# Second attention: three waits of the front moved, and scores issued one head ahead of the transposed scores

## The chip, the core and the metric

The kernel runs on one core of a Trainium2 chip. Its engines run side by side and wait for one another by semaphores: TensorE (PE) multiplies matrices and transposes, VectorE (DVE), ScalarE (ACT) and GpSimd (POOL) work elementwise, and SyncE (SP) issues DMAs. The metric is device time in microseconds (us) from launch to end; lower is better.

## The reference, cut to what matters

```python
x = x + attention_a(layernorm(x)); x = x + ffn(layernorm(x))
x = x + attention_b(layernorm(x), ...)      # the part that is changed
x = x + ffn(layernorm(x))                   # x: 16 sequences of 512 tokens, 256 wide

def attention_b(x, ...):                    # 16 heads of 16 columns
    Q, K, V = projections(x)                # with biases
    scores = Q @ K.T / sqrt(16)             # per head, 512 x 512
    scores = where(causal, -1e9, scores)
    scores = scores * head_gates            # one gate per sequence and head
    attn = softmax(scores)
    return (attn @ V) @ wo.T + bo
```

## The kernel before

The program runs its stages one after another: first attention and routing, experts, the second attention (`stage_b`, tiles named `b_...`), routing and experts again. Only `stage_b` is touched. Each engine has its own instruction stream, written out by hand in the order in which it issues; semaphores (`then_inc`, `wait_ge`) tie the streams together. Nothing reorders them.

`stage_b` is a software pipeline over the 16 sequences. In `step(k)` four sequences are at work: sequence k is projected, k-1 gets its scores and row maxima, k-2 its transposed scores, exp and sums over values, and k-3 is divided, projected out and stored. Steps 3 to 15 do all four; steps 0 to 2 and 16 to 18 fill and drain the pipeline.

A full step has a front and a heads phase. In the front PE does, in this order: two small transposes of the maxima, the transposes of the normalised tokens (L2009), those of the sums of k-3 (L2015), the query and key projections (L2023), the value projections of the four token blocks (L2031, each block into one of two banks of `p_p`), the suffix sums of the values (L2042, L2045; they stand for the masked keys in the softmax), the transposes of the context (L2057), and the output projection with its bias (L2064, L2065, four blocks, again two banks of `p_p`). The other engines take the results away: DVE the projections into `qf` (L1883, L1885), a small add (L1888), the context, the residual adds `xr` (L1894); ACT the cast of the projections (L1781), the values `vw` (L1785), the suffix sums `suf` (L1790) and the transposed context into `xT` (L1795). POOL then splits the projections into three bf16 parts with three subtractions (L1710 to L1712). At the front's end DVE scales the four token blocks of the next sequence (`normalise`, L1926), from SBUF into SBUF.

In the heads phase PE works through four groups of four heads. For a head, `weights` computes transposed scores (L2117) into three banks `p_t`, and `scores` the scores (L2105) into three banks `p_s`; a mask is added to each diagonal block by one more matmul (L2118, L2106). ACT takes the exp of `p_t` into `pt` (L1804, two instructions a head), and DVE reduces `p_s` to row maxima (`maxima`, L1932, four instructions a head). Each bank is written for the next head only when its reader has finished. After a group, `sums` (L2129) multiplies the exps of its four heads with the values; DVE copies the result away (L1899, `sums_out`).

The order inside a group before the change:

```python
for g in range(GH):
    if t:
        weights(k, par, GH * j + g)
    if s:
        scores(k, par, GH * j + g)
if t:
    sums(k, par, j)
```

Of the kernel before, what the change touches and what calls it, by code (L numbers as in the profile page):

```python
# [15 lines left out]
P = 128  # L16
# [4 lines left out]
DC = D // P  # L21
# [1493 lines left out]
def stage_b(nc, x, wq, bq, wk, bk, wv, bv, wo, bo, pw1, pb1, pw2, pb2, sw1, sb1, sw2, sb2, parts, out):  # L1515
# [10 lines left out]
    with Stage(nc, "b") as st:  # L1526
# [204 lines left out]
        def _(act):  # L1731
# [38 lines left out]
            def step(k, par, proj=True, s=True, t=True, fin=True):  # L1770
                if t:
                    act.wait_ge(mt_ps, k - 1)
                    wait(act, m_in, 48 * (k - 2))
                    nc.scalar.copy(mT[:, :, :], p_p[:, 1, 0:P].bitcast(BF16).rearrange("p (a n) -> p a n", a=2)).then_inc(mt_ok, 1)
                if proj:
                    act.wait_ge(xt_ps, k + 1)
                    nc.scalar.copy(xT[:, :, :], p_t[:, 0:2, :]).then_inc(xt_ok, 1)

                    act.wait_ge(qk_ev, 4 * k + 4)
                    wait(act, parts_out, 16 * k)  # L1780
                    nc.scalar.copy(flat(qp[:, 0, :, :]), flat(qf[:, :, :])).then_inc(qk_hi, 1)  # L1781
                    wait(act, va_ok, k)
                    for i in range(BT):
                        act.wait_ge(v_ps, BT * k + i + 1)
                        nc.scalar.copy(vw[:, i, :], p_p[:, i % 2, 0:D]).then_inc(v_ev, 1)  # L1785
                if t:
                    wait(act, back_ev, BT * (k - 2))
                    for i in range(BT):
                        act.wait_ge(suf_ps, BT * (k - 2) + i + 1)
                        nc.scalar.copy(suf[:, i, :, :].rearrange("p h c -> p (h c)"), SUF[i][:, 0:HEADS * VW]).then_inc(suf_ev, 1)  # L1790
                    act.wait_ge(w_ready, k - 1)
                    nc.scalar.activation(wm[:, :, :], wm[:, :, :], ACT.Exp).then_inc(w_exp, 1)
                if fin:
                    act.wait_ge(ct_ps, k - 2)
                    nc.scalar.copy(xT[:, :, :], p_s[:, 0:2, :]).then_inc(ct_ok, 1)  # L1795
                if t:
                    for j in range(HG):
                        group = HG * (k - 2) + j
                        for g in range(GH):
                            if g == 0:  # L1800
                                act.wait_ge(pv_ps, group + 1)
                            for m, (lo, hi) in enumerate(((0, 512), (512, WIDTH))):
                                act.wait_ge(t_ps, 2 * (GH * group + g) + m + 1)
                                nc.scalar.activation(pt[:, g, lo:hi], p_t[:, :, :].rearrange("p a n -> p (a n)")[:, lo:hi], ACT.Exp).then_inc(exp_ev, 1)  # L1804
# [4 lines left out]
        def _(dve):  # L1809
# [57 lines left out]
            def step(k, par, proj=True, s=True, t=True, fin=True):  # L1867
                if fin:
                    dve.wait_ge(sw_ok, k - 2)
                    for i in range(BT):  # L1870
                        dve.wait_ge(back_ps, BT * (k - 3) + i + 1)
                        V.tensor_tensor(ob[:, i, :, :], BACK[i].rearrange("p (h c) -> p h c", c=GW)[:, :, 0:VW], suf[:, i, :, :], ALU.add).then_inc(back_ev, 1)
                    dve.wait_ge(back_ev, BT * (k - 2))
                    ch.then(V.reciprocal(rd[:, :, :].unsqueeze(3), ob[:, :, :, HD:VW]))
                    V.tensor_tensor(cx[:, :, :].rearrange("p i (h c) -> p i h c", c=HD), ob[:, :, :, 0:HD],
                                    rd[:, :, :].unsqueeze(3).to_broadcast([P, BT, HEADS, HD]), ALU.mult).then_inc(ctx_ok, 1)
                if proj:
                    wait(dve, q_parts, k)
                    for j in range(4):
                        dve.wait_ge(qk_ps, 4 * k + j + 1)  # L1880
                        src = QK[j]
                        if j < 2:
                            V.tensor_scalar(qf[:, j, :], src, bcol[:, j:j + 1], gq[:, j, bass.ds(k, 1)], ALU.add, ALU.mult).then_inc(qk_ev, 1)  # L1883
                        else:
                            V.tensor_scalar(qf[:, j, :], src, bcol[:, j:j + 1], None, ALU.add).then_inc(qk_ev, 1)  # L1885
                if t:
                    wait(dve, sw_ok, k - 2)
                    V.tensor_tensor(wm[:, :, :], mneg[:, par, :, :], ng[:, bass.ds(k - 2, 1), :].rearrange("p a h -> p h a").to_broadcast([P, HEADS, BT]), ALU.add).then_inc(w_ready, 1)  # L1888
                if fin:
                    dve.wait_ge(xr_in, 16 * (k - 2))  # L1890
                    for i in range(BT):
                        dve.wait_ge(o_ps, BT * (k - 3) + i + 1)
                        x_t = xr[:, i, :]
                        V.tensor_tensor(x_t, p_p[:, i % 2, 0:D], x_t, ALU.add).then_inc(o_ev, 1)  # L1894
                if proj and k < BATCH - 1:
                    normalise(k + 1)
                def sums_out(j):
                    dve.wait_ge(pv_ps, HG * (k - 2) + j + 2)
                    V.tensor_copy(flat(oT[:, bass.ds(j, 1), :]), p_p[:, 0, :]).then_inc(ot_ok, 1)  # L1899

                if s or t:
                    for j in range(HG - 1):
                        if s:
                            for g in range(GH):
                                maxima(k, par, GH * j + g)
                        if t:
                            sums_out(j)
                if s:
                    for g in range(GH):
                        maxima(k, par, GH * (HG - 1) + g)  # L1910
                if s:
                    dve.wait_ge(smax, H3 * k + 3)
                    wait(dve, mt_ps, k - 1)
                    m = mneg[:, 1 - par, :, :].rearrange("p h i -> p (h i)")
                    ch.then(V.tensor_copy(mpart[:, 0, :], m))
                    ch.then(V.tensor_tensor(mrest[:, 0, :], m, mpart[:, 0, :], ALU.subtract))
                    ch.then(V.tensor_copy(mpart[:, 1, :], mrest[:, 0, :]))
                    ch.then(V.tensor_tensor(mrest[:, 1, :], mrest[:, 0, :], mpart[:, 1, :], ALU.subtract))
                    V.tensor_copy(mpart[:, 2, :], mrest[:, 1, :]).then_inc(m_ok, 1)
                if t:  # L1920
                    sums_out(HG - 1)
# [23 lines left out]
        def _(pe):  # L1945
# [47 lines left out]
            def step(k, par, proj=True, s=True, t=True, fin=True):  # L1993
# [23 lines left out]
                if proj:  # L2017
# [9 lines left out]
                    for i in range(BT):  # L2027
                        if i >= 2:
                            pe.wait_ge(v_ev, BT * k + i - 1)
                        for c in range(DC):  # L2030
                            last = mm(p_p[:, i % 2, 0:D], xT[:, c, i * P:(i + 1) * P], wT[:, c, 2 * D:3 * D], start=c == 0, stop=c == DC - 1)  # L2031
                        last.then_inc(v_ps, 1)
                if t:
                    pe.wait_ge(vs_ok, k - 1)
                    for i in range(BT):
# [9 lines left out]
                            last = mm(dst, ones[:, :], behind, start=False, stop=True)  # L2045
                        last.then_inc(suf_ps, 1)
                if fin:
                    pe.wait_ge(ctx_ok, k - 2)
                    if proj:
                        pe.wait_ge(qk_ev, 4 * k + 4)  # L2050
                        pe.wait_ge(v_ev, BT * k + BT)
                    elif t:
                        pe.wait_ge(mt_ok, k - 1)
                    pe.wait_ge(back_ev, BT * (k - 2))
                    for c in range(DC):
                        for i in range(BT):
                            last = tr(p_s[:, c, i * P:(i + 1) * P], cx[:, i, c * P:(c + 1) * P], ident[:, :])  # L2057
                    last.then_inc(ct_ps, 1)
                    pe.wait_ge(ct_ok, k - 2)
                    for i in range(BT):  # L2060
                        if i >= 2:
# [9 lines left out]
                if t:  # L2071
                    pe.wait_ge(ones_in, 32)
                    pe.wait_ge(m_in, 48 * (k - 1))
                    wait(pe, suf_ev, BT * (k - 1))
                    wait(pe, o_ev, BT * (k - 2))
                    if proj:
                        pe.wait_ge(qk_ev, 4 * k + 4)
                        pe.wait_ge(v_ev, BT * k + BT)
                    else:
                        pe.wait_ge(mt_ok, k - 1)  # L2080
                elif s:
                    pe.wait_ge(qk_ev, 4 * k + 4)
                if not (s or t):
                    return
                pe.sem_inc(heads_on, 1)
                for j in range(HG):

                    for g in range(GH):
                        if t:
                            weights(k, par, GH * j + g)  # L2090
                        if s:
                            scores(k, par, GH * j + g)
                    if t:
                        sums(k, par, j)

# [25 lines left out]
            def sums(k, par, j):  # L2121

                group = HG * (k - 2) + j
                pe.wait_ge(vg_ok, group + 1)
                pe.wait_ge(ot_ok, group + 1)
                pe.wait_ge(exp_ev, 2 * GH * group + 2 * GH + 2)
# [53 lines left out]
```

## Time and profile before

| | us |
|---|---|
| median of 3 runs | 2879.46 (2874.92 to 2888.62) |
| the profiled execution | 2879.93 |
| its span, first to last instruction | 2878.2 |
| one full step of the second attention | 61.31 |

The profile is of one execution. Its rows give an instruction's start and length and, in brackets, how long its engine was idle before it and which instruction released it. Ends of matmuls are modelled. A wait for several semaphores is put down to the one that came last.

### The profile page before, as it was taken

The numbers are of one execution on the slowest core, as the hardware profiler recorded it, in microseconds if no ns is written. First come the engines' busy times: TensorE is split into PE (matmuls) and PEld (weight loads), VectorE is DVE, ScalarE is ACT, GpSimd is POOL, SyncE is SP. The second block draws the span as 40 slices with busy tenths as digits, with TensorE's granted clock in tenths as the row PEclk, the third lists the DMA queues.
The fourth block names the chain that finished last, engine by engine and source line by source line (L and its number), as shares of the span: only waits on it lengthen the run. The fifth ranks groups of instructions, "written<-read, shape, count | busy, mean of one in ns | idle before, by whom it ended". The sixth has DMA issues, their size and how long they took to land. (4 is left out here: it accounts for less than half of the span.)

```text
span 2878.2 us, 38268 instructions
## 1 busy us (share of the span) xinstructions
PE 2494.9 (87%) x14146; PEld 1572.8 (55%) x14146; DVE 1517.1 (53%) x3750; ACT 935.9 (33%) x1614; POOL 860.0 (30%) x781
## 2 busy tenths in 40 slices
PE   6888888749999996659999999999988685999998
PEld 3344444435666664325666666666655483666665
DVE  5999998942222223645666665666655262222221
ACT  4555555421101010104444444444444370101010
POOL 2556665551111111133322323322320053111111
PEclk9999998869999998859999999999999657999999
DMA  8000000013332323195556575656560462232321
GB/s 260 15 23 30 34 34 28 32 66 121 107 116 103 118 103 110 61 147 82 103 105 107 98 110 102 115 96 108 99 103 31 135 246 86 99 119 99 115 95 51
DMA packets 224166, 274.23 MB, mean 95 GB/s; under 512 B 20679, under 2 KB 203717, under 8 KB 224018
## 3 DMA queue, kind: packets, MB, share of 16 engines
q1 hardware_dynamic: 206790, 236.21, 34.4%
q0 software_dynamic: 12592, 33.26, 3.2%
q10 hardware_dynamic: 4636, 2.79, 0.3%
q8 instruction: 92, 1.51, 0.2%
q14 instruction: 56, 0.46, 0.1%
HBM read 180.04 MB, written 92.67 MB: 95 GB/s over the span
## 5 line engine op out<-in xcount | busy, mean ns | idle before, releaser
L1932 DVE TENSOR_REDUCE b_mneg<-b_p_s 128x1 f32<-128x512 f32 (+3 forms) x1024 | 416.6, 482 | 34.1 <-PE b_p_s L2106 34.1
L1804 ACT ACTIVATE b_pt<-b_p_t 128x512 f32<-128x512 f32 (+1 forms) x512 | 339.9, 703 | 287.0 <-PE b_p_t L2118 287.0
L2105 PE MATMUL b_p_s<-b_ks,b_qs 96*128 96x512 bf16 (+3 forms) x1024 | 241.6, 311 | 22.6 <-DMA b_ks<-parts 20.9
L2117 PE MATMUL b_p_t<-b_qs,b_ks 99*128 99x512 bf16 (+3 forms) x1024 | 232.1, 301 | 21.6 <-DVE b_xr L1894 13.7
L1000 PE MATMUL m_p_h<-m_xeT,m_w 128*128 128x512 f32 x512 | 224.5, 597 | 4.7 <-DMA m_w<-in_L_ffn_w 4.7
L1009 PE MATMUL m_p_y<-m_w,m_hT 128*128 128x256 f32 x1024 | 225.0, 380 | 1.6 <-issue 0.8
L1451 PE MATMUL n_p_y<-n_w,n_hT 128*128 128x256 f32 x1024 | 225.0, 380 | 1.6 <-issue 0.8
L1442 PE MATMUL n_p_h<-n_xeT,n_w 128*128 128x512 f32 x512 | 224.1, 596 | 0.9 <-DVE n_xeT L1336 0.9
L1009 PEld LDWEIGHTS m_p_y<-m_w,m_hT 128*128 128x128 f32 x1024 | 193.2, 190 | 30.9 <-issue 5.3
L1451 PEld LDWEIGHTS n_p_y<-n_w,n_hT 128*128 128x128 f32 x1024 | 193.2, 190 | 30.9 <-issue 5.3
L2106 PE MATMUL b_p_s<-b_mask_s,b_ident_b 128*128 128x128 bf16 x1024 | 192.8, 225 | 0.0
L2118 PE MATMUL b_p_t<-b_mask_t,b_ident_b 128*128 128x128 bf16 x1024 | 186.1, 220 | 0.0
L1161 POOL DMA_INDIRECT out_x<-n_ye,n_dest x64 | 63.0, 985 | 409.6 <-DVE n_ye L1351 402.9
L907 POOL DMA_INDIRECT x<-m_ye,m_dest x64 | 61.6, 962 | 412.9 <-DVE m_ye L961 412.9
L2129 PE MATMUL b_p_p<-b_pt,b_vg 128*32 128x512 f32 (+3 forms) x2048 | 156.9, 447 | 15.3 <-ACT b_pt L1804 15.3
L1710 POOL TENSOR_TENSOR b_qp<-b_qf,b_qp 128x2048 bf16<-128x2048 f32 x16 | 65.2, 4076 | 342.9 <-ACT b_qp L1781 342.9
L1717 POOL COPY b_vg<-b_va 128x272 f32<-128x272 f32 x64 | 28.1, 439 | 456.8 <-PE b_p_p L2129 456.8
L1000 PEld LDWEIGHTS m_p_h<-m_xeT,m_w 128*128 128x128 f32 x512 | 98.0, 192 | 121.9 <-issue 116.0
L1442 PEld LDWEIGHTS n_p_h<-n_xeT,n_w 128*128 128x128 f32 x512 | 97.8, 191 | 117.9 <-issue 117.1
L923 ACT ACTIVATE m_hT<-m_p_h 128x512 f32<-128x512 f32 x64 | 38.2, 597 | 372.5 <-PE m_p_h L1000 372.5
L1228 ACT ACTIVATE n_hT<-n_p_h 128x512 f32<-128x512 f32 x64 | 38.2, 597 | 368.4 <-PE n_p_h L1442 368.4
L2117 PEld LDWEIGHTS b_p_t<-b_qs,b_ks 99*128 99x128 bf16 x1024 | 99.8, 97 | 100.5 <-ACT b_pt L1804 34.9
(387 smaller groups left out, 4519.8 us busy)
## 6 DMA issues: line engine op xcount, KB each, us to landing
m_w<-in_L_ffn_w SPq DMA_DIRECT2D x32, 1024.0 KB, 8.5
n_w<-in_L_ffn_w SPq DMA_DIRECT2D x32, 1024.0 KB, 8.4
parts<-b_qp SPq DMA_DIRECT2D x16, 1536.0 KB, 6.0
b_qs<-parts SPq DMA_DIRECT2D x192, 128.0 KB, 4.6
b_ks<-parts SPq DMA_DIRECT2D x192, 128.0 KB, 7.4
rows<-a_zero SPq DMA_DIRECT2D x16, 520.0 KB, 11.5
m_xe<-rows SPq DMA_DIRECT2D x16, 520.0 KB, 3.5
n_xe<-rows SPq DMA_DIRECT2D x16, 520.0 KB, 3.6
```

The lines of the kernel that those rows point to most:

```text
L1000: last = mm(p_h[:, j % 2, :], w1_s[:, par, c, j * P:(j + 1) * P], xeT[:, c, :], start=c == 0, stop=c == DC - 1)
L1009: last = mm(p_y[:, c % 2, 0:D], hT[:, j, c * P:(c + 1) * P], w2_s[:, par, j, :], start=j == 0, stop=j == FC - 1)
L1442: last = mm(p_h[:, j % 2, :], w1_s[:, par, c, j * P:(j + 1) * P], xeT[:, c, :], start=c == 0, stop=c == DC - 1)
L1451: last = mm(p_y[:, c % 2, 0:D], hT[:, j, c * P:(c + 1) * P], w2_s[:, par, j, :], start=j == 0, stop=j == FC - 1)
L1710: ch.then(pool.tensor_tensor(flat(qp[:, 1, :, :]), flat(qf[:, :, :]), flat(qp[:, 0, :, :]), ALU.subtract))
L1804: nc.scalar.activation(pt[:, g, lo:hi], p_t[:, :, :].rearrange("p a n -> p (a n)")[:, lo:hi], ACT.Exp).then_inc(exp_ev, 1)
L1932: red = lambda i, src: V.tensor_reduce(to(i), src, AX.X, ALU.max, negate=True)
L2105: mm(p_s[:, m, lo:hi], query(i), keys(i), start=True, stop=False, skip_group_check=True)
L2106: last = mm(p_s[:, m, hi - P:hi], ident_b[:, :], mask_s[:, :], start=False, stop=True, skip_group_check=True)
L2117: mm(p_t[:, bank, lo:lo + SEQ - j * P], key(j), queries(j), start=True, stop=False, skip_group_check=True)
L2118: last = mm(p_t[:, bank, lo:lo + P], ident_b[:, :], mask_t[:, :], start=False, stop=True, skip_group_check=True)
L2129: last = mm(p_p[g * GW:(g + 1) * GW, 0, b * P:SEQ], vg[:, b, g, :], pt[:, g, SPAN[b]:SPAN[b] + SEQ - b * P], start=b == 0, stop=b == BT - ...
```

## The change

- The four copies of the values (`vw`) go from ACT to DVE, where they stand between the small add and the residual adds.
- PE transposes the context ahead of the suffix sums, no longer behind them; ACT copies it (`xT`) ahead of the suffix sums' copies.
- PE's waits for the residual adds (`o_ev`), the value copies (`v_ev`) and the maxima's copy (`mt_ok`) stand no longer ahead of the heads but ahead of the first group's `sums`.
- PE issues `scores` of head 0 first, and then, for every head h, `weights(h)` and `scores(h + 1)`. DVE's maxima follow: five heads before the first `sums_out`, then four, four and three.

The core of the diff:

```diff
 ACT
-                    wait(act, va_ok, k)
-                    for i in range(BT):
-                        act.wait_ge(v_ps, BT * k + i + 1)
-                        nc.scalar.copy(vw[:, i, :], p_p[:, i % 2, 0:D]).then_inc(v_ev, 1)
+                if fin:
+                    act.wait_ge(ct_ps, k - 2)
+                    nc.scalar.copy(xT[:, :, :], p_s[:, 0:2, :]).then_inc(ct_ok, 1)
...
-                if fin:
-                    act.wait_ge(ct_ps, k - 2)
-                    nc.scalar.copy(xT[:, :, :], p_s[:, 0:2, :]).then_inc(ct_ok, 1)
 DVE
+                if proj:
+                    wait(dve, va_ok, k)
+                    for i in range(BT):
+                        dve.wait_ge(v_ps, BT * k + i + 1)
+                        V.tensor_copy(vw[:, i, :], p_p[:, i % 2, 0:D]).then_inc(v_ev, 1)
...
+                for j in range(HG):
+                    if s:
+                        for h in range(GH * j + min(j, 1), min(GH * j + GH + 1, HEADS)):
+                            maxima(k, par, h)
+                    if t and j < HG - 1:
+                        sums_out(j)
 PE
+                if fin:
+                    pe.wait_ge(ctx_ok, k - 2)
...
+                            last = tr(p_s[:, c, i * P:(i + 1) * P], cx[:, i, c * P:(c + 1) * P], ident[:, :])
+                    last.then_inc(ct_ps, 1)
...
-                    wait(pe, o_ev, BT * (k - 2))
...
+                if s:
+                    scores(k, par, 0)
                 for j in range(HG):
-
-                    for g in range(GH):
+                    for h in range(GH * j, GH * j + GH):
                         if t:
-                            weights(k, par, GH * j + g)
-                        if s:
-                            scores(k, par, GH * j + g)
+                            weights(k, par, h)
+                        if s and h + 1 < HEADS:
+                            scores(k, par, h + 1)
...
+                if j == 0:
+                    wait(pe, o_ev, BT * (k - 2))
+                    pe.wait_ge(v_ev, BT * min(k + 1, BATCH))
+                    pe.wait_ge(mt_ok, k - 1)
```

PE, from the value projections to the output projection, before (`b_cx` is the context, `b_after` and `b_ones` belong to the suffix sums):

```order
L2031 MATMUL b_p_p<-b_wT,b_xT 128x256 x8
L2042 MATMUL b_p_s<-b_va,b_after 128x272
L2045 MATMUL b_p_s<-b_vs,b_ones 128x272
...
L2042 MATMUL b_p_t<-b_va,b_after 128x272
L2057 MATMUL b_p_s<-b_ident,b_cx 128x128 x8
L2064 MATMUL b_p_p<-b_wT,b_xT 128x256 x2
```

And the same place in the changed kernel:

```order
L2028 MATMUL b_p_p<-b_wT,b_xT 128x256 x8
L2037 MATMUL b_p_s<-b_ident,b_cx 128x128 x8
L2048 MATMUL b_p_s<-b_va,b_after 128x272
L2051 MATMUL b_p_s<-b_vs,b_ones 128x272
...
L2048 MATMUL b_p_t<-b_va,b_after 128x272
L2063 MATMUL b_p_p<-b_wT,b_xT 128x256 x2
```

The eight transposes of the context moved from behind the suffix sums to ahead of them.

PE where the heads begin, before: the last bias of the output projection, the transposed scores of head 0 (`b_p_t`), then its scores (`b_p_s`):

```order
L2065 MATMUL b_p_p<-b_bias,b_ones_b 128x256
L2117 MATMUL b_p_t<-b_qs,b_ks 128x512
L2118 MATMUL b_p_t<-b_mask_t,b_ident_b 128x128
...
L2105 MATMUL b_p_s<-b_ks,b_qs 128x512
L2106 MATMUL b_p_s<-b_mask_s,b_ident_b 128x128
```

And in the changed kernel:

```order
L2064 MATMUL b_p_p<-b_bias,b_ones_b 128x256
L2101 MATMUL b_p_s<-b_ks,b_qs 128x512
L2102 MATMUL b_p_s<-b_mask_s,b_ident_b 128x128
...
L2113 MATMUL b_p_t<-b_qs,b_ks 128x512
L2114 MATMUL b_p_t<-b_mask_t,b_ident_b 128x128
```

The scores of head 0 moved ahead of its transposed scores, and all later scores with them.

DVE, one step from the small add (`b_wm`) to the second copy of sums (`b_oT`), before:

```order
L1888 TENSOR_TENSOR b_wm<-b_mneg,b_ng 128x64
L1894 TENSOR_TENSOR b_xr<-b_p_p,b_xr 128x256 x4
L1926 TENSOR_SCALAR b_stg<-b_xb,b_mean,b_rstd 128x256 x4
L1932 TENSOR_REDUCE b_mneg<-b_p_s 128x1 x16
L1899 COPY b_oT<-b_p_p 128x512
L1932 TENSOR_REDUCE b_mneg<-b_p_s 128x1 x16
L1899 COPY b_oT<-b_p_p 128x512
```

And in the changed kernel:

```order
L1884 TENSOR_TENSOR b_wm<-b_mneg,b_ng 128x64
L1889 COPY b_vw<-b_p_p 128x256 x4
L1895 TENSOR_TENSOR b_xr<-b_p_p,b_xr 128x256 x4
L1923 TENSOR_SCALAR b_stg<-b_xb,b_mean,b_rstd 128x256 x4
L1929 TENSOR_REDUCE b_mneg<-b_p_s 128x1 x20
L1900 COPY b_oT<-b_p_p 128x512
L1929 TENSOR_REDUCE b_mneg<-b_p_s 128x1 x16
L1900 COPY b_oT<-b_p_p 128x512
```

Four copies of the values came in ahead of the residual adds, and the first run of reductions grew from four heads (16) to five (20).

## Rows read from the trace of the kernel before

**Rows 1.** Timeline of PE, two step starts: start us, length, instruction, count.
```profile
1716.95 0.28 PE L1999 MATMUL b_p_p<-b_ident_b,b_mpart 128*128 128x128 bf16 x2
...
1778.26 0.28 PE L1999 MATMUL b_p_p<-b_ident_b,b_mpart 128*128 128x128 bf16 x2
```
**Rows 2.** Busy time by engine, heads of one step: PE, PEld, DVE, ACT, POOL, PEclk.
```profile
1742.00:1778.00 36.00, 35.20 (x380) 22.14 (x384) 30.05 (x76) 21.27 (x32) 7.47 (x8) 1.00 0.55 114
```
**Rows 3.** Timeline of PE, front of the same step; in brackets its idle time before.
```profile
1729.77 1.99 PE L2031 MATMUL b_p_p<-b_wT,b_xT 128*128 128x256 f32 x8 [1.32 <-ACT b_vw L1785]
1731.60 0.62 PE L2042 MATMUL b_p_s<-b_va,b_after 128*128 128x272 f32 x2
...
1734.81 1.04 PE L2057 MATMUL b_p_s<-b_ident,b_cx 128*128 128x128 f32 x8
1736.95 1.13 PE L2064 MATMUL b_p_p<-b_wT,b_xT 128*128 128x256 f32 x4 [1.10 <-ACT b_xT L1795]
...
1739.00 1.03 PE L2064 MATMUL b_p_p<-b_wT,b_xT 128*128 128x256 f32 x4
...
1740.84 0.27 PE L2065 MATMUL b_p_p<-b_bias,b_ones_b 128*128 128x256 bf16 x1
1742.05 0.38 PE L2117 MATMUL b_p_t<-b_qs,b_ks 99*128 99x512 bf16 x1 [0.93 <-DVE b_xr L1894]
```
**Rows 4.** Timeline of DVE, the same step.
```profile
1738.30 0.42 DVE L1894 TENSOR_TENSOR b_xr<-b_p_p,b_xr 128x256 f32<-128x256 f32 x1 [10.65 <-PE b_p_p L2065]
...
1741.15 0.42 DVE L1894 TENSOR_TENSOR b_xr<-b_p_p,b_xr 128x256 f32<-128x256 f32 x1 [0.55 <-PE b_p_p L2065]
1741.49 1.63 DVE L1926 TENSOR_SCALAR b_stg<-b_xb,b_mean,b_rstd 128x256 f32<-128x256 f32 x4
...
1743.31 6.50 DVE L1932 TENSOR_REDUCE b_mneg<-b_p_s 128x1 f32<-128x512 f32 x16 [0.18 <-PE b_p_s L2106]
```
**Rows 5.** Timeline of POOL, the same step: the third subtraction.
```profile
1737.84 4.07 POOL L1712 TENSOR_TENSOR b_qp<-b_qf,b_qp 128x2048 bf16<-128x2048 f32 x1
```
**Rows 6.** Timeline of PE, last head of the first group, and its sums.
```profile
1746.86 0.38 PE L2117 MATMUL b_p_t<-b_qs,b_ks 99*128 99x512 bf16 x1
...
1747.64 0.38 PE L2105 MATMUL b_p_s<-b_ks,b_qs 96*128 96x512 bf16 x1
...
1748.80 2.36 PE L2129 MATMUL b_p_p<-b_pt,b_vg 128*32 128x512 f32 x32 [0.19 <-ACT b_pt L1804]
```
**Rows 7.** Timelines of DVE and POOL in the first attention.
```profile
205.80 1.76 DVE L511 TENSOR_SCALAR a_rp<-a_tabs,a_rw 128x8 f32<-128x8 f32 x1
...
205.19 2.35 POOL L281 TENSOR_TENSOR a_pv<-a_pv 128x1024 f32<-128x1024 f32 x1 [3.84 <-ACT a_pv L377]
```
**Rows 8.** Line 511: shortest/median/longest ns, first and last start.
```profile
L511 DVE TENSOR_SCALAR a_rp<-a_tabs,a_rw x16: 230/1766/1855, 43.2 to 559.1; 128x8 f32<-128x8 f32 x16
```
**Rows 9.** Line 1926, the same columns.
```profile
L1926 DVE TENSOR_SCALAR b_stg<-b_xb,b_mean,b_rstd x64: 394/406/571, 1197.8 to 2049.3; 128x256 f32<-128x256 f32 x64
```
**Rows 10.** Groups by line and shape, DVE: busy us, mean ns, idle before.
```profile
L1932 DVE TENSOR_REDUCE b_mneg<-b_p_s 128x1 f32<-128x512 f32 x208 | 143.2, 688 | 21.6 <-PE b_p_s L2106 21.6
```
**Rows 11.** Timeline of PE, output projection of step 16.
```profile
2159.95 2.08 PE L2064 MATMUL b_p_p<-b_wT,b_xT 128*128 128x256 f32 x4 [3.10 <-DVE b_xr L1894]
...
2163.35 0.27 PE L2065 MATMUL b_p_p<-b_bias,b_ones_b 128*128 128x256 bf16 x1
```
**Rows 12.** Busy time by engine there, columns as in rows 2.
```profile
2160.00:2163.00 3.00, 3.00 (x8) 2.27 (x9) 0.64 (x2) 0.00 (x0) 0.00 (x0) 0.51 0.00 0
```
**Rows 13.** Timelines of POOL and DVE, step 2.
```profile
1306.53 4.08 POOL L1710 TENSOR_TENSOR b_qp<-b_qf,b_qp 128x2048 bf16<-128x2048 f32 x1 [55.21 <-ACT b_qp L1781]
1310.68 4.07 POOL L1711 TENSOR_TENSOR b_qf<-b_qf,b_qp 128x2048 f32<-128x2048 f32 x1
...
1314.13 0.69 DVE L1932 TENSOR_REDUCE b_mneg<-b_p_s 128x1 f32<-128x512 f32 x1 [8.19 <-PE b_p_s L2106]
```
**Rows 14.** Timeline of PE, where the heads of step 17 begin.
```profile
2214.16 0.38 PE L2117 MATMUL b_p_t<-b_qs,b_ks 99*128 99x512 bf16 x1 [0.82 <-DVE b_xr L1894]
```

More of the change, by code:

```diff
@@ L1899, in sums_out @@
                     V.tensor_copy(flat(oT[:, bass.ds(j, 1), :]), p_p[:, 0, :]).then_inc(ot_ok, 1)
-                if s or t:
-                    for j in range(HG - 1):
-                        if s:
-                            for g in range(GH):
[L1905 to L1910, printed above, removed]
+                for j in range(HG):
[4 more added lines that the diff above has]
+                        sums_out(j)
                 if s:
@@ L2032, in step @@
                         last.then_inc(v_ps, 1)
+                if fin:
+                    pe.wait_ge(ctx_ok, k - 2)
+                    if proj:
+                        pe.wait_ge(qk_ev, 4 * k + 4)
+                    pe.wait_ge(back_ev, BT * (k - 2))
+                    for c in range(DC):
+                        for i in range(BT):
+                            last = tr(p_s[:, c, i * P:(i + 1) * P], cx[:, i, c * P:(c + 1) * P], ident[:, :])
+                    last.then_inc(ct_ps, 1)
                 if t:
@@ L2047, in step @@
                 if fin:
-                    pe.wait_ge(ctx_ok, k - 2)
                     if proj:
-                        pe.wait_ge(qk_ev, 4 * k + 4)
                         pe.wait_ge(v_ev, BT * k + BT)
@@ L2053, in step @@
                         pe.wait_ge(mt_ok, k - 1)
[L2054 to L2058, printed above, removed]
                     pe.wait_ge(ct_ok, k - 2)
@@ L2074, in step @@
                     wait(pe, suf_ev, BT * (k - 1))
-                    wait(pe, o_ev, BT * (k - 2))
                     if proj:
                         pe.wait_ge(qk_ev, 4 * k + 4)
-                        pe.wait_ge(v_ev, BT * k + BT)
-                    else:
-                        pe.wait_ge(mt_ok, k - 1)
                 elif s:
@@ L2085, in step @@
                 pe.sem_inc(heads_on, 1)
+                if s:
+                    scores(k, par, 0)
                 for j in range(HG):
-                    for g in range(GH):
+                    for h in range(GH * j, GH * j + GH):
                         if t:
-                            weights(k, par, GH * j + g)
-                        if s:
-                            scores(k, par, GH * j + g)
+                            weights(k, par, h)
+                        if s and h + 1 < HEADS:
+                            scores(k, par, h + 1)
                     if t:
```

## The prediction

> **What bounds the kernel now.** The change touches the second attention alone. I read its thirteen full steps (3 to 15) in the timeline: they are alike, one every 61.31 us [rows 1], so one of them is enough. From 1742 to 1778 the same step is its heads: PE is busy 35.20 of 36.00 us at granted clock 1.00, and DVE 30.05 [rows 2]. PE is the bound there, and DVE is close behind it: sixteen reductions, four heads, take 6.50 us without a gap [rows 4], 1.62 us a head, against 0.78 us for one head's transposed scores on PE (1746.86 to 1747.64 [rows 6]) and, with the same sizes, as much for its scores. The timeline of PE ahead of the heads shows what is left to win: three idle pieces of 1.32 us (the values' copy on ACT), 1.10 us (ACT's copy of the context) and 0.93 us (DVE's last residual add), 3.35 us a step [rows 3]. The ends of matmuls are modelled late by some tenths, so from issue to issue it may be up to 0.6 us more.
>
> **The change part by part.** *The values' copies to DVE.* On ACT they stand behind a long cast. On DVE they stand behind the projections' scalings and a small add, and there DVE has nothing to do: its next row, at 1738.30, shows 10.65 us of idle time before it [rows 4]. Four copies fit there: the nearest row, an add of the same 256 columns out of PSUM, takes 0.42 us [rows 4]. If that cover were gone, each copy would hold back two matmul groups; it isn't. The new wait on va_ok is for POOL work of the step before, and only DVE's residual adds queue behind it. Gain: the 1.32 us.
>
> *The context's transposes ahead of the suffix sums.* The suffix matmuls, 3.21 us from 1731.60 to 1734.81 [rows 3], now cover ACT's copy. Gain: the 1.10 us. ACT's order follows it, and its suffix copies are not late, since the heads begin some 4 us after the last suffix sum. No DMA is moved.
>
> *The wait for the last residual add moves to the first sums.* PE's heads may begin 0.93 us earlier. Together PE is ready for the heads at about 1742.05 - 3.35 = 1738.7 us of this step.
>
> *Scores one head ahead.* The head phase now begins with the scores of head 0, then the transposed scores of head 0, then the scores of head 1. The three banks of scores hold one head, so the scores of head 1 wait for DVE's maxima of head 0. And the first sums, which stood behind four heads of scores, now stand behind five. So DVE's first reduction has become the event that sets the phase. What is DVE doing then? In its queue the maxima stand behind the residual adds and behind the four scalings of the next sequence (L1926). Before, these ended at 1743.12 and the first reduction began at 1743.31, with 0.18 us of wait for PE [rows 4]. With the front 2.42 us shorter up to the output projection, the last add moves from 1741.15 to about 1738.7 and the scalings from 1741.49 to about 1739.1.
>
> *But POOL is then in the middle of its third subtraction*, 1737.84 to 1741.91 [rows 5]. Its start hangs on ACT's cast, ahead of everything that the change moves, so it stays. In the first attention a DVE scaling from SBUF to SBUF took 1.76 us beside such a POOL operation and ended with it: 205.80 to 207.56 against 205.19 to 207.54 [rows 7]. Over all sixteen its median is 1.77 us, its shortest 0.23 [rows 8]. In the second attention the four scalings are of the same kind, and the first of them, at 1741.49 [rows 4], meets the last 0.4 us of the subtraction; their longest is 0.57 us against a median of 0.41 [rows 9]. Two readings: it is held until POOL is done, or it is slowed in proportion (0.16 us lost in 0.4 of overlap, so some 0.6 us over four scalings). I take the first: the row nearest in kind shows a wait to POOL's end.
>
> The Trainium skill, SBUF — State Buffer, section Who interferes with whom, speaks against this change: a DVE operation in a two-port mode (scalings from SBUF to SBUF can enter one) and a GpSimd operation exclude each other for a whole instruction, and the second to issue is fully blocked. The trace of the first attention agrees (1.77 us against 0.23). By that rule the sum is the one below; by proportion it would be that of the second part of rival C.
>
> *The sum for one step.* The first scaling is let go where it was before, some 0.2 us before POOL's recorded end, so the four end at 1743.1 again and the first reduction can start at about 1743.05, only 0.26 us earlier than now. From there: twelve reductions (three quarters of 6.50 us, 4.88) to 1747.93, some 0.23 for the semaphore and the last two matmuls of scores (an estimate, as these are a quarter of the 0.78), the transposed scores of head 3 0.78, and then what lies between their end and the sums today, 1748.80 - 1747.64 = 1.16 us, ACT's exp [rows 6]. First sums at 1750.1 instead of 1748.80: **1.3 us later**. The sixteen reductions end at 1749.55 and the fifth head's scores some 0.2 us after, so these are not later still. The other three groups keep their length: as many scores and transposed scores lie between two sums as before, and behind the last the exp is the gate, as now. So 3.35 us are won and given back, and 1.3 us are lost besides.
>
> *The clock.* PE issues two heads' worth (1.57 us) from 1738.7 and then waits from 1740.3 at the latest to 1743.05 + 0.69, the first reduction's length [rows 10], so 1743.8: 3.5 us, by the longer front gain 4.1. In step 16 PE sat idle for 3.10 us; after it [rows 11] the clock was granted at 0.51, 1.2 GHz for 2.4 [rows 12], and two output projections took 3.40 us (2159.95 to 2163.35) where 1739.00 to 1740.84 [rows 3] is 1.84: 1.56 us lost. From this 0.45 us of slack comes off, the reductions' 1.62 us a head against PE's 1.57 and ACT's gate behind it: 1.1 us for one such loss. Bounds: nothing, if the clock holds, and two such losses, 2.7 us. I take 1.5, nearer to one, because the new idle time is longer than the row's. A step then costs **+2.8 us**, and there are twelve with scalings (3 to 14): +33.6.
>
> *The other steps.* Step 15 scales nothing, so DVE is free: reductions from about 1739.1 by this step's clock, first sums 7.05 us on, 1746.1: -2.7. Step 2 has no residual adds; its scalings, now behind the values' copies, meet POOL's first two subtractions (1306.53 and 1310.68 [rows 13]). Two scalings may pass between them, the other two wait for the second, 1314.75. First reduction at 1315.4 against 1314.13 [rows 13], plus the 1.57 us for the fifth head: +2.8, with the clock +4.3; bounds -0.7 (all pass after the first) and +6.8 (one after each). Step 16 waits for a DMA: -0.2. Step 17 has no scores and saves its 1.10 (as in [rows 3]) and 0.82 us [rows 14]: -1.9. Sum: 33.6 - 2.7 + 4.3 - 0.2 - 1.9 = +33. The profiled execution took 2879.93 us (its span 2878.2), 0.5 us over the median: 2880 + 33 = **2913 us, 1.1% slower**.
>
> **The rivals.** *A, the forecast:* scalings held, clock lost. *B, held, but the clock stays:* 12 x 1.3 - 2.7 + 2.8 - 0.2 - 1.9 = +13.6, 2893.5 us. For it: idle pieces of 1.3 us leave the clock at 1.00 in the heads behind them [rows 2]. Against it: the idle time is more than twice that, and the row at 3.10 us lost it. *C, the scalings run beside POOL, and the change does what it says* (the other side, faster). Then the first reduction is at about 1738.65 + 0.42 + 1.63 = 1740.7, the sums 7.05 later, 1747.7: -1.1 us, by the longer front gain -1.5; with the other steps (-2.7, -0.7, -0.2, -1.9) -19 to -24, 2856 to 2861 us. Slowed in proportion: some 0.6 us less a step, 2864 to 2868. It decides at one point: whether the first scaling ends before 1740 or with POOL at about 1741.9. For it: scalings and subtractions met for only 0.4 us so far. *D, the first subtraction that it meets is the second one*, because the front shrinks more than I count: the two would have to move 0.8 us further; then two scalings pass at 1737.8 and the others wait again: as A.
>
> **How the numbers follow.** A 0.62, B 0.19, C 0.16, something slower than A 0.03 (a lost clock in the first sums too). The time is A's, 2913. A's own range is 2904 to 2930 (1.1 to 2.7 us of clock a step, step 2 between its bounds); with B, and a margin on it, the range is 2885 to 2930 and leaves C and the tail out. A difference of 0.5% (14 us) is about what this kernel's measurement can tell from none; B lies on that line. Faster 0.15, within 0.5% 0.13, slower 0.72.
>
> **What would show it.** Right: in steps 3 to 14 the three idle pieces are gone, the first scaling at about 1739.1 of the step lasts some 3 us and ends with POOL's third subtraction, the first reduction comes at 1743, PE waits 3 to 4 us behind the transposed scores of head 0, the granted clock shows drops there, and the steps are 62.6 us (B) to 65 us. Step 15 alone is shorter, about 58.6. Wrong: scalings of 0.4 us at 1739 and steps below 61 us; or idle pieces that stay in the front because DVE's value copies come late.

## The result and the profile after

The changed kernel takes 2924.85 us (median of 4 runs, 2914.47 to 2936.21); the kernel before, beside it, 2882.6. The ratio is 1.0149 with a 95% interval of 1.0100 to 1.0198: slower, as forecast, and inside the range, 12 us above the predicted 2913.

The profiled execution of after took 2936.21 us, the slowest of its four. The second attention alone went from 1147.6 us (1123.3 to 2270.9) to 1198.9 (1125.0 to 2324.0), +51.3; the remaining 5 us of difference between the two profiles lie in stages that are untouched. By its steps: 3 to 14 take 64.86 us each once settled, 42.9 us more in all than the twelve before; step 2 +9.1; step 15 -3.2; step 16 -1.2; step 17 to the end +2.4; the steps ahead of 2 +1.3.

The timeline of PE, one full step of after (start us, length; idle time before in brackets), to be laid beside [rows 3, 6]:

```profile
1685.92 0.28 PE L1996 MATMUL b_p_p<-b_ident_b,b_mpart 128*128 128x128 bf16 x2
...
1695.54 3.62 PE L2028 MATMUL b_p_p<-b_wT,b_xT 128*128 128x256 f32 x16
1698.99 1.04 PE L2037 MATMUL b_p_s<-b_ident,b_cx 128*128 128x128 f32 x8
...
1703.08 1.03 PE L2063 MATMUL b_p_p<-b_wT,b_xT 128*128 128x256 f32 x4
...
1706.97 0.38 PE L2101 MATMUL b_p_s<-b_ks,b_qs 96*128 96x512 bf16 x1
...
1708.49 0.22 PE L2114 MATMUL b_p_t<-b_mask_t,b_ident_b 128*128 128x128 bf16 x1
1712.75 0.61 PE L2101 MATMUL b_p_s<-b_ks,b_qs 96*128 96x512 bf16 x1 [4.04 <-DVE b_mneg L1929]
...
1721.32 2.36 PE L2129 MATMUL b_p_p<-b_pt,b_vg 128*32 128x512 f32 x32 [0.17 <-ACT b_pt L1800]
...
1750.78 0.28 PE L1996 MATMUL b_p_p<-b_ident_b,b_mpart 128*128 128x128 bf16 x2
```

The three idle pieces of the front are gone: the heads begin 21.05 us into the step (1706.97 - 1685.92), where they began at 25.10 (1742.05 - 1716.95). PE then computes the scores and the transposed scores of head 0 and stands still for 4.04 us, waiting for DVE's first maxima. The first sums start at 35.40 us of the step; before it was 31.85 (1748.80). What DVE and POOL do meanwhile (timelines of both, against [rows 4, 5]):

```profile
1707.17 0.42 DVE L1895 TENSOR_TENSOR b_xr<-b_p_p,b_xr 128x256 f32<-128x256 f32 x1 [0.55 <-PE b_p_p L2064]
1707.52 3.51 DVE L1923 TENSOR_SCALAR b_stg<-b_xb,b_mean,b_rstd 128x256 f32<-128x256 f32 x1
...
1712.02 3.34 DVE L1929 TENSOR_REDUCE b_mneg<-b_p_s 128x1 f32<-128x512 f32 x8
1716.62 1.73 DVE L1929 TENSOR_REDUCE b_mneg<-b_p_s 128x1 f32<-128x512 f32 x4 [1.26 <-PE b_p_s L2102]
1719.06 3.27 DVE L1929 TENSOR_REDUCE b_mneg<-b_p_s 128x1 f32<-128x512 f32 x8 [0.71 <-PE b_p_s L2102]
...
1702.65 4.08 POOL L1711 TENSOR_TENSOR b_qf<-b_qf,b_qp 128x2048 f32<-128x2048 f32 x1
1706.82 4.07 POOL L1712 TENSOR_TENSOR b_qp<-b_qf,b_qp 128x2048 bf16<-128x2048 f32 x1
```

The first scaling starts 0.70 us into POOL's third subtraction and ends with it, at 1711.03 against 1710.89. It takes 3.51 us, where the median before was 0.41 [rows 9]; over the whole kernel the 64 scalings have gone from 25.1 to 83.5 us. The first reduction starts at 26.10 us of the step, 0.26 earlier than before, though PE was ready 4.05 us earlier. The Trainium skill, SBUF — State Buffer, section Who interferes with whom, says that of a DVE operation in a two-port mode and a GpSimd one, whichever issues first has the shared ports for its whole instruction and the other is fully blocked; the trace agrees (3.51 us against 0.41).

Behind the wait DVE itself waits for PE, 1.26 and 0.71 us. The busy times of that place show why (columns as in [rows 2]; the granted clock is the third number from the right):

```profile
1707.50:1712.02 4.52, 1.21 (x14) 0.78 (x12) 4.52 (x5) 1.30 (x2) 3.81 (x2) 0.94 0.05 16
1712.02:1718.29 6.27, 5.54 (x28) 3.33 (x29) 5.01 (x13) 1.58 (x3) 0.00 (x0) 0.50 0.98 324
1718.29:1722.00 3.71, 3.54 (x38) 2.24 (x40) 3.00 (x9) 2.56 (x4) 0.00 (x0) 1.00 0.00 0
```

When PE takes up work again the clock is granted at 0.50, 1.2 GHz, until 1718.29. PE works 5.54 us there. At 2.4 GHz I reckon half of that (an estimate), so some 2.8 us are lost. The first sums come 2.24 us later than with the full clock (the order alone and the filler, below), so some 0.5 come back from slack. Before, this place ran at 1.00 [rows 2].

Step 2 (POOL, DVE and PE, against [rows 13]):

```profile
1309.29 4.08 POOL L1710 TENSOR_TENSOR b_qp<-b_qf,b_qp 128x2048 bf16<-128x2048 f32 x1 [45.16 <-ACT b_qp L1781]
1313.45 4.06 POOL L1711 TENSOR_TENSOR b_qf<-b_qf,b_qp 128x2048 f32<-128x2048 f32 x1
1317.59 4.05 POOL L1712 TENSOR_TENSOR b_qp<-b_qf,b_qp 128x2048 bf16<-128x2048 f32 x1
...
1309.98 0.42 DVE L1889 COPY b_vw<-b_p_p 128x256 f32<-128x256 f32 x1 [0.44 <-PE b_p_p L2028]
1310.33 11.90 DVE L1923 TENSOR_SCALAR b_stg<-b_xb,b_mean,b_rstd 128x256 f32<-128x256 f32 x4
1322.15 3.33 DVE L1929 TENSOR_REDUCE b_mneg<-b_p_s 128x1 f32<-128x512 f32 x8
...
1322.88 0.61 PE L2101 MATMUL b_p_s<-b_ks,b_qs 96*128 96x512 bf16 x1 [7.21 <-DVE b_mneg L1929]
```

Each of the three subtractions holds one scaling until it ends, and the four take 11.90 us. PE waits 7.21.

### The profile page after: what moved, and what is told of

It reads as the page before. It is cut to its first block and busy times, and to the rows that moved or that the text cites. A ratio compares the mean times of both kernels' runs of the same rounds, so it can differ in the third digit from the quotient of the medians.

```text
span 2934.5 us, 38285 instructions
## 1 busy us (share of the span) xinstructions
PE 2534.5 (86%) x14146; PEld 1599.0 (54%) x14146; DVE 1607.9 (55%) x3814; ACT 916.5 (31%) x1550; POOL 860.1 (29%) x781
## 5 line engine op out<-in xcount | busy, mean ns | idle before, releaser
L2101 PE MATMUL b_p_s<-b_ks,b_qs 96*128 96x512 bf16 (+3 forms) x1024 | 260.5, 328 | 72.7 <-DVE b_mneg L1929 57.4
L2113 PE MATMUL b_p_t<-b_qs,b_ks 99*128 99x512 bf16 (+3 forms) x1024 | 247.2, 316 | 7.0 <-ACT b_pt L1800 7.0
L2102 PE MATMUL b_p_s<-b_mask_s,b_ident_b 128*128 128x128 bf16 x1024 | 203.9, 235 | 0.0
L2114 PE MATMUL b_p_t<-b_mask_t,b_ident_b 128*128 128x128 bf16 x1024 | 194.1, 227 | 0.0
L2101 PEld LDWEIGHTS b_p_s<-b_ks,b_qs 96*128 96x128 bf16 x1024 | 106.0, 104 | 159.5 <-DVE b_mneg L1929 104.2
L1000 PEld LDWEIGHTS m_p_h<-m_xeT,m_w 128*128 128x128 f32 x512 | 98.2, 192 | 121.2 <-issue 116.5
```

What stands on the lines that cost most here:

```text
L1000: last = mm(p_h[:, j % 2, :], w1_s[:, par, c, j * P:(j + 1) * P], xeT[:, c, :], start=c == 0, stop=c == DC - 1)
L2101: mm(p_s[:, m, lo:hi], query(i), keys(i), start=True, stop=False, skip_group_check=True)
L2102: last = mm(p_s[:, m, hi - P:hi], ident_b[:, :], mask_s[:, :], start=False, stop=True, skip_group_check=True)
L2113: mm(p_t[:, bank, lo:lo + SEQ - j * P], key(j), queries(j), start=True, stop=False, skip_group_check=True)
L2114: last = mm(p_t[:, bank, lo:lo + P], ident_b[:, :], mask_t[:, :], start=False, stop=True, skip_group_check=True)
```

## The experiments

All ratios are to the kernel before, run beside them, with 95% intervals. A step is the distance between the starts of the maxima's transposes. "Rest" is from the start of step 16 to the end of the second attention, and the last column is the whole of the second attention in the profile.

| kernel | median us | ratio | step 3 to 14 | step 2 | step 15 | rest | second attention |
|---|---|---|---|---|---|---|---|
| before | 2882.6 | 1 | 61.31 | 58.4 | 61.3 | 124.8 | 1147.6 |
| after | 2924.85 | 1.0149 (1.0100 to 1.0198) | 64.86 | 67.5 | 58.1 | 126.0 | 1198.9 |
| order alone | 2913.14 | 1.0084 (1.0039 to 1.0129) | 62.62 | 59.0 | 62.1 | 127.2 | 1167.7 |
| front alone | 2907.86 | 1.0079 (1.0041 to 1.0116) | 62.61, 63.58 | 65.0 | 57.3 | 121.2 | 1168.0 |
| POOL waits | 2863.56 | 0.9917 (0.9885 to 0.9949) | 59.41 | 68.1 | 58.1 | 120.6 | 1126.8 |
| filler | 2914.95 | 1.0069 (1.0027 to 1.0110) | 62.63 | 67.7 | 58.1 | 126.3 | 1171.6 |
| scalings last | 2848.28 | 0.9840 (0.9771 to 0.9909) | 58.11 | 59.8 | 58.1 | 122.0 | 1103.2 |
| front, scalings amid the heads | 2827.15 | 0.9796 (0.9738 to 0.9854) | 57.27 | 56.9 | 57.3 | 124.1 | 1092.1 |
| the same, old place in steps 16 to 18 | 2822.06 | 0.9777 (0.9713 to 0.9840) | 57.27 | 57.3 | 57.3 | 121.5 | 1089.9 |

The kernel before, run beside them, took 2882.6 us with after, 2886.72 with the next four and 2894.72 with the last three, so ratios are to be compared and not medians. Three medians missed what was expected: the order alone and the filler were to take 2895 us, the front alone 2875 to 2895. The first two have the expected step. But in their profiles the stages that no edit touches took 1745.8 and 1751.7 us (the span less the second attention), and 1730.6 in the profile of before; why is not known. So what an edit does is read from the steps. The ratios agree with them: what each makes of the time before it lies within 9 us of the change of the last column.

The theory is A of the prediction: POOL holds the scalings and with them the first reduction, the new order costs a head, and the wait costs clock. The rivals are that the moved front pays and the order alone costs it all; that the clock costs nothing; and that something other than the scalings sits ahead of the first reduction.

**The order alone**, in the kernel before:

```diff
+                if s:
+                    scores(k, par, 0)
...
-                            weights(k, par, GH * j + g)
-                        if s:
-                            scores(k, par, GH * j + g)
+                            weights(k, par, h)
+                        if s and h + 1 < HEADS:
+                            scores(k, par, h + 1)
```

> The kernel before with one part of the change: scores one head ahead, and DVE's maxima in that order. The front stays. Hold theory (the scalings waited for POOL, and the clock fell in the idle time that this made): here the scalings stay where they were, at 24.5 us of the step, so the first reduction is at 26.1 us as in the changed kernel, the first sums 1.3 us later than before; PE is idle for less than 1 us there, so the clock stays at 1.00. Step 62.6 us, 2895 us in all. Rival (the new order of the heads costs by itself what was measured): step 64.9 us, about 2925 us.

A step takes 62.62 us, +1.31, the price worked out for a fifth head ahead of the first sums. These start at 33.15 us of the step, 1.30 later than before. The front is long again, so the scalings meet only the subtraction's end, and the clock holds (DVE and busy times):

```profile
1702.22 1.63 DVE L1922 TENSOR_SCALAR b_stg<-b_xb,b_mean,b_rstd 128x256 f32<-128x256 f32 x4
1703.77 8.06 DVE L1928 TENSOR_REDUCE b_mneg<-b_p_s 128x1 f32<-128x512 f32 x20
...
1704.00:1711.00 7.00, 6.59 (x66) 4.29 (x68) 7.00 (x18) 5.26 (x8) 0.00 (x0) 1.00 0.85 281
```

**The front alone**: the changed kernel with the heads in their old order, on PE and in DVE's maxima:

```diff
-                if s:
-                    scores(k, par, 0)
...
-                            weights(k, par, h)
-                        if s and h + 1 < HEADS:
-                            scores(k, par, h + 1)
+                            weights(k, par, GH * j + g)
+                        if s:
+                            scores(k, par, GH * j + g)
```

> The changed kernel with the heads in the old order (transposed scores, then scores of the same head; maxima four and four). Hold theory: the front is 3.4 us shorter, but the first scaling is still held until POOL's third subtraction ends, the first reduction stays at 26.1 us of the step (before: 26.4), and the first sums at 31.6 (before: 31.85): step 61.1 us if the clock stays, 62 to 62.7 if the idle time of 3.3 us ahead of the second head's scores costs it; 2875 to 2895 us. Rival (only the order of the heads is to blame, the front gains what it says): step 57.5 to 58 us, about 2835 us.

PE's heads begin at 21.05 us of the step, 4.05 earlier than before, and yet the step is longer, 62.61 and 63.58 us by turns: the second is worse than the upper end of what was expected, 62.7. The first reduction stands at 26.11. So the front's gain alone is not merely hidden, it is given back and more.

```profile
1695.13 4.59 DVE L1927 TENSOR_SCALAR b_stg<-b_xb,b_mean,b_rstd 128x256 f32<-128x256 f32 x4
1699.64 3.27 DVE L1933 TENSOR_REDUCE b_mneg<-b_p_s 128x1 f32<-128x512 f32 x8
...
1701.20:1704.60 3.40, 3.40 (x21) 2.30 (x20) 2.14 (x6) 1.41 (x2) 0.00 (x0) 0.50 1.04 346
```

In this step the clock is at 0.50 for 3.4 us, in the next (1762.61 to 1769.43) for 6.8; these are the two lengths of the step.

**POOL waits**: in steps 3 to 14 the third subtraction starts only when the scalings are done.

```diff
+                    if fin and k < BATCH - 1:
+                        pool.wait_ge(staged, BT * (k + 2))
                     pool.tensor_tensor(flat(qp[:, 2, :, :]), flat(qf[:, :, :]), flat(qp[:, 1, :, :]), ALU.subtract).then_inc(q_parts, 1)
```

> The changed kernel, but POOL's third subtraction waits until the four scalings are done (steps 3 to 14); nothing else moves. Hold theory: the scalings take 0.4 us each, the first reduction comes at about 23.1 us of the step instead of 26.1, PE is idle for some 1.2 us there, the clock stays at 1.00, step 59.7 us, 2860 us in all. Rival (the first reduction waits for something else, or the order of the heads costs by itself): step 62 us or more.

One wait added to the changed kernel makes its step 5.45 us shorter, and the kernel faster than before (DVE, then POOL):

```profile
1672.52 1.37 DVE L1925 TENSOR_SCALAR b_stg<-b_xb,b_mean,b_rstd 128x256 f32<-128x256 f32 x4
1673.81 8.06 DVE L1931 TENSOR_REDUCE b_mneg<-b_p_s 128x1 f32<-128x512 f32 x20
...
1674.04 4.07 POOL L1714 TENSOR_TENSOR b_qp<-b_qf,b_qp 128x2048 bf16<-128x2048 f32 x1 [2.29 <-DVE b_stg L1925]
```

The scalings take 0.41 us each and the first reduction comes 3.2 us sooner, at 22.88 of the step. PE stands still for 0.84 us where it stood 4.04, and the granted clock stays at 1.00 over the whole step. This settles that it is the meeting with POOL's subtraction, and not the scalings' place as such, that holds DVE.

**Filler**: the changed kernel with 60 small matmuls, whose result nobody reads, where PE waits in steps 3 to 14.

```diff
+                        if h == 0 and proj and fin and k < BATCH - 1:
+                            pe.wait_ge(o_ev, BT * (k - 2))
+                            for _ in range(60):
+                                mm(p_p[:, 1, 256:384], ident_b[:, :], ones_b[:, :], start=True, stop=True, skip_group_check=True)
                         if s and h + 1 < HEADS:
```

> The changed kernel with 60 small matmuls (128 columns, into a part of a bank that nothing reads) behind the transposed scores of head 0 in steps 3 to 14, some 3.5 us of work in PE's idle time. If the idle time costs the clock, and the clock the 2.2 us beyond the 1.3: granted clock 1.00 in the first group, step 62.6 us, 2895 us in all. If the clock is not what costs them, the step stays at 64.9 us.

More work, and the step is 2.23 us shorter, 62.63. DVE's rows are those of after (the scalings 4.61 us), but the clock stays at 1.00 and the twenty reductions run without a gap, as in the order alone:

```profile
1717.20:1724.00 6.80, 5.91 (x56) 3.83 (x56) 6.80 (x18) 3.94 (x6) 0.00 (x0) 1.00 0.90 297
...
1712.60 4.61 DVE L1923 TENSOR_SCALAR b_stg<-b_xb,b_mean,b_rstd 128x256 f32<-128x256 f32 x4
1717.13 8.05 DVE L1929 TENSOR_REDUCE b_mneg<-b_p_s 128x1 f32<-128x512 f32 x20
```

The first sums start at 33.17 us of the step, as in the order alone. Twelve such steps make 27 us; the ratios, 1.0149 and 1.0069, differ by some 23.

**Scalings last**: the changed kernel with the scalings at the end of DVE's step.

```diff
-                if proj and k < BATCH - 1:
-                    normalise(k + 1)
                 def sums_out(j):
...
+                if proj and k < BATCH - 1:
+                    normalise(k + 1)
                 if t:
                     sums_out(HG - 1)
```

> The changed kernel with one edit: DVE's four scalings of the next sequence stand at the end of DVE's step, ahead of the last copy of sums, and no longer ahead of the first row maxima. Theory (the place of the scalings ahead of the maxima, against POOL's subtractions, is what holds the first reduction): every step from 3 to 14 becomes like step 15 of the changed kernel, which has no scalings, so 58.1 to 58.6 us instead of 64.9; the first reduction starts at about 21.5 us of the step, the scalings take 0.4 us each, the granted clock stays at full speed; step 2 falls below 61 us. Sum 12 x -6.5 and some -6 for step 2: about 2840 us, ratio to the kernel before 0.985. Rival (DVE or POOL holds the front for another reason, such as POOL's own order or the values' copies): steps stay above 62 us and scalings at the end of the step only move the wait to the next step's first transposes, ratio over 1.0.

Steps 3 to 14 are now as step 15, 58.11 us, and the first reduction starts at 21.60. The rival, another cause ahead of the reduction, is out. DVE's reductions and POOL's third subtraction lie side by side here, and neither is slowed:

```profile
1668.24 8.06 DVE L1929 TENSOR_REDUCE b_mneg<-b_p_s 128x1 f32<-128x512 f32 x20
...
1667.54 4.08 POOL L1712 TENSOR_TENSOR b_qp<-b_qf,b_qp 128x2048 bf16<-128x2048 f32 x1
```

The Trainium skill, same section, says that DVE's reductions never contend on this chip; the trace agrees, with 8.06 us for twenty of them here and 8.06 in the order alone, where POOL was done.

**The front, with the scalings amid the heads**: the front's moved waits, the old order, and the scalings behind the first group's maxima.

```diff
+                        if j == 0 and proj and k < BATCH - 1:
+                            normalise(k + 1)
                         if t:
                             sums_out(j)
```

> The three moved waits of the front alone, with the heads in their old order, and DVE's four scalings behind the maxima of the first group, ahead of the first copy of sums. Theory: with the scalings out of the way the front's gain of some 4 us a step comes through, and the old order doesn't pay for a fifth head ahead of the first sums: steps 3 to 14 take 57.3 us, as step 15 did with the front alone (57.27), against 61.31 before; step 17 keeps its loss of about 2 us. Stage 12 x -4.0 - 4 (step 15) - 1 + 2: about 2830 us, ratio 0.982. Rival 1 (scalings among the maxima cost the heads their 1.7 us, since DVE is close behind PE there): 59 us a step, 2850 us, ratio 0.989. Rival 2 (the front gain never comes through in a full step): steps of 61 us or more, ratio 0.997 or above.

57.27 us a step, 4.04 less than before: the whole of the front's 4.05 us arrives. The scalings hide in the time in which DVE waits for the first sums (1.37 us for four), so the rival that they cost the heads 1.7 us is out:

```profile
1646.62 6.50 DVE L1935 TENSOR_REDUCE b_mneg<-b_p_s 128x1 f32<-128x512 f32 x16 [0.64 <-PE b_p_s L2107]
1653.04 1.37 DVE L1929 TENSOR_SCALAR b_stg<-b_xb,b_mean,b_rstd 128x256 f32<-128x256 f32 x4
1654.53 0.69 DVE L1898 COPY b_oT<-b_p_p 128x512 f32<-128x512 f32 x1
```

Step 15, which scales nothing, shows what the order costs where nothing is held: 57.3 us with the old one, here and in the front alone, and 58.1 with the new one.

**The same, with the context's transposes in their old place in steps 16 to 18**, which project nothing:

```diff
-                if fin:
+                if fin and proj:
                     pe.wait_ge(ctx_ok, k - 2)
...
+                    if not proj:
+                        pe.wait_ge(ctx_ok, k - 2)
```

> As the run with the front's moved waits and the scalings behind the first group's maxima, and in steps 16 to 18, which project nothing, the transposes of the context and ACT's copy of them stand in their old place behind the suffix sums. Theory (in step 17 the moved transposes make PE wait for DVE's context with nothing to cover it, and the clock falls): steps 3 to 14 as in that run, and from the start of step 17 to the end of the stage about 70 us as before, not 72.7, so 2.5 to 4 us less in sum, some 2826 us, ratio 0.981; the suffix sums of step 17 run at full clock. Rival (step 17's loss comes from elsewhere, such as the sums' waits): 72 us or more again, no difference.

From the start of step 17 to the end it takes 67.7 us, against 70.9 in the run with the transposes moved. But other runs with the moved transposes took 67.3 to 72.7 there, so that difference alone proves nothing. Nor did the run that it is compared with have the loss that was to be saved: its suffix matmuls of step 17 run at full clock already, 0.62 us a pair (2142.12). Over the nine profiles the length of this stretch goes, by and large, with its mean granted clock: 0.90 in the three of 67.3 to 67.6 us, 0.87 here and 0.88 in the order alone (68.8 us), 0.85 in before (70.2), 0.83 in the two of 70.9 and 72.0, 0.81 in after (72.7). What is fixed is the distance from step 17's start to its heads, at full clock: 12.51 us with the old place, 13.32 with the new one (scalings last), 13.50 before. The old place is 0.8 us better; the rest of the expected 2.5 to 4 us is not shown. Of all kernels this one has the lowest median, 2822.06 us, though it can't be told from the last one.

## Why the prediction was right, and where its sizes were off

*The front and the values' copies: as predicted.* The three idle pieces went, and 4.05 us were won up to the heads, the upper end of 3.35 plus 0.6. DVE's copies fitted into its idle time.

*The scalings held by POOL: as predicted, and shown.* The first reduction was forecast at 1743.05 in the step that starts at 1716.95, that is at 26.10, and it stands at 26.10. With POOL made to wait it comes at 22.88. The proportional reading (rival C) would have had the first scaling end after about 0.6 us; it took 3.51.

*The fifth head ahead of the first sums: as predicted.* +1.3 forecast, +1.31 in the order alone.

*The clock: right in kind, too small.* I took 1.5 us a step, "nearer to one" loss, and it is 2.24 (35.40 in after against 33.15 and 33.17 in the order alone and the filler). The row in step 16 showed 3.40 us of work at the low clock [rows 11], and here it was 5.54. Twelve times 0.74 is 9 us. Rival B, in which the clock stays, is what the filler made.

*Step 2: the step that failed is "Two scalings may pass between them".* Only one passes between two subtractions that follow each other, so the bound "one after each", +6.8, came, and the clock (0.55 from 1322.15 to 1330) on top: +9.1 against +4.3.

*Step 17: that it saves its two waits, 1.10 and 0.82 us, failed.* Both waits are gone, but the moved transposes meet DVE's context. In a full step the projections cover that; here there are none (PE, changed kernel):

```profile
2253.64 0.60 PE L2012 MATMUL b_p_t<-b_ident,b_oT 128*128 128x128 f32 x4
2256.62 1.09 PE L2037 MATMUL b_p_s<-b_ident,b_cx 128*128 128x128 f32 x8 [2.38 <-DVE b_cx L1871]
2257.55 1.07 PE L2048 MATMUL b_p_s<-b_va,b_after 128*128 128x272 f32 x2
...
2256.62:2262.00 5.38, 5.38 (x21) 4.36 (x22) 0.08 (x1) 1.78 (x3) 0.00 (x0) 0.68 0.10 34
```

The same place where the scalings stand last, with the same instructions on PE:

```profile
2171.56 1.09 PE L2037 MATMUL b_p_s<-b_ident,b_cx 128*128 128x128 f32 x8 [2.38 <-DVE b_cx L1871]
2172.49 0.62 PE L2048 MATMUL b_p_s<-b_va,b_after 128*128 128x272 f32 x2
...
2171.00:2176.00 5.00, 4.44 (x24) 3.87 (x25) 0.64 (x2) 2.23 (x5) 0.00 (x0) 1.00 0.22 76
```

The wait of 2.38 us is the same, but a pair of suffix matmuls takes 1.07 us in the one and 0.62 in the other. Up to the heads step 17 takes 15.01 us in after (2251.34 to 2266.35), 13.32 here, 13.50 before. So even at full clock the move gains 0.2 us there and not 1.9, and the low clock costs another 1.7. I costed the move at a gain because I took its cover from a full step.

*The sum.* Forecast +33; in the profile +51.3 for the second attention: the clock and what else steps 3 to 14 add give +9.3 over the forecast, step 2 +4.8, step 17 +4.3, the steps ahead of 2 +1.3 (not counted at all), steps 15 and 16 -1.5. By medians it is +42. The profiled run was the slowest of four: +51.3 on 2880 would be 2931, just outside the range, so that the median lies in it, 5 us below its upper end, owes something to luck. The direction, and in the full steps place and mechanism, were right; three terms came out worse than taken: the clock and step 2 in size, step 17 even in sign.

## What to carry to other kernels

Before a front is shortened, look at what the engine that comes next has in its queue, and at what that will meet at the earlier time: here four scalings of 0.4 us, which cost almost nothing where they stood, met a 4 us instruction of POOL. Work that nobody waits for (the next sequence's scalings) belongs behind the work that is waited for; moved there, the same front gave its full 4 us a step. A move that is hidden in a full step must be costed anew in the steps that fill and drain the pipeline.

## What the runs showed of the hardware that was not expected

- A row of short DVE scalings from SBUF to SBUF does not slip through between two POOL subtractions that lie 0.08 us apart: of four, three are held, one by each of three subtractions, and they take 11.90 us where they take 1.37 alone. DVE's copies and adds out of PSUM (0.42 us at 1309.98 and 1707.17, and 0.42 at 1696.67 and 2263.7, where POOL subtracts nothing) and its reductions keep their length beside the same subtractions, and the subtractions keep theirs (4.05 to 4.08).
- After idle times of nearly one length, 3.22 and 2.95 us in neighbouring steps of the front alone, the granted clock was low for 3.4 us in one and for 6.8 in the next; in step 17 the same wait of 2.38 us was followed by the half clock in two kernels (after and the filler) and by the full one in the four others with the moved transposes. The Trainium skill, TensorE: Matmul & The Clock Gate, section Part 1: The HAM clock gate, says that at a kernel's start the number of slow matmuls varies from run to run of the same kernel; of each kernel there is one trace, so no run here shows that.
- Matmuls that do nothing useful paid: 60 of them, 3.5 us, in a wait of 4 us kept the granted clock at 1.00 and made the step 2.23 us shorter.
